# Routing stage of a two-layer transformer: an earlier logit maximum, counts by TensorE, and the slot comparison as six passes

**Trace summary.** One profiled execution on the slowest core, in us unless ns is written; L12 is line 12 of the kernel. 1 busy time (PEld: TensorE's weight loads), 2 busy tenths in 40 slices (PEclk: granted clock), 3 DMA queues, 4 the chain that ended last, 5 costly groups with the idle time before them and its releaser, 6 DMA issues.

```text
span 2141.6 us, 26952 instructions
## 1 busy us (share of the span) xinstructions
PE 1969.6 (92%) x9242; PEld 1227.2 (57%) x9242; DVE 1147.0 (54%) x2915; ACT 975.9 (46%) x2244; POOL 968.8 (45%) x777
## 2 busy tenths in 40 slices
PE   7899999999999999999999898899999998689994
PEld 4555555555565545556555455555555555668883
DVE  4454546555454654546555655555555555844445
ACT  3453444445354444535455445445454444423331
POOL 0434344453524345354434344434544340667772
PEclk9999999999999999999999999999999998999997
DMA  6300000000000000000000000000000000358996
GB/s 236 118 1 0 23 1 28 1 23 1 12 12 0 23 0 23 1 0 21 4 1 1 1 1 1 1 1 1 1 1 1 1 16 20 107 150 232 240 239 162
DMA packets 51059, 91.19 MB, mean 43 GB/s; under 512 B 9968, under 2 KB 36592, under 8 KB 50416
## 3 DMA queue, kind: packets, MB, share of 16 engines
q1 hardware_dynamic: 38640, 72.72, 10.2%
q0 software_dynamic: 12288, 16.79, 4.2%
HBM read 72.32 MB, written 17.17 MB: 42 GB/s over the span
## 4 chain that ended last, share of the span: by engine, by line
PE 80%; DVE 13%; ACT 3%; issue 2%; DMA 1%; DVEq 0%; SPq 0%; ACTq 0%
PE sco L560 20%; PE ps L655 11%; PE ps L669 11%; PE ps L692 7%; PE ps L673 6%; PE ps L544 6%; PE sco L794 4%; PE ps L546 3%; PE sco L812 2%; DVE Ss L1113 2%; PE ps L801 1%; PE ps L802 1%; DVE rtv L1113 1%; ACT big L851 1%; DVE big L1346 1%
## 5 line engine op out<-in xcount | busy, mean ns | idle before, releaser
L1439 POOL TENSOR_TENSOR rtv<-big,att 128x512 f32<-128x512 f32 (+1 forms) x135 | 171.6, 1271 | 807.9 <-ACT big L863 803.5
L655 PEld LDWEIGHTS ps<-ident,big 128*128 128x128 f32 x2304 | 273.6, 142 | 216.4 <-issue 155.8
L655 PE MATMUL ps<-ident,big 128*128 128x128 f32 x2304 | 330.3, 277 | 38.6 <-DVE big L1125 9.8
L851 ACT ACTIVATE big<-rtv,nmax 128x128 f32<-128x128 f32 (+7 forms) x256 | 198.2, 774 | 301.7 <-DVE nmax L1113 301.6
L1234 DVE COPY PTs<-ps 128x512 f32<-128x512 f32 x216 | 148.9, 689 | 330.1 <-PE ps L655 329.5
L669 PE MATMUL ps<-PTs,vbig 128*128 128x512 f32 x576 | 296.2, 605 | 14.4 <-DVE PTs L1234 13.6
L560 PE MATMUL sco<-hT,big 128*128 128x512 f32 (+3 forms) x768 | 294.6, 502 | 0.2
L851 ACT ACTIVATE big<-Ss,nmax 128x128 f32<-128x128 f32 (+7 forms) x256 | 197.9, 773 | 167.0 <-DVE nmax L1113 166.0
L1113 DVE CUSTOM_DVE_ANT_0 rtv<-sco,rtv 128x128 f32<-128x128 f32 (+7 forms) x256 | 192.8, 753 | 91.8 <-PE sco L560 88.4
L1113 DVE CUSTOM_DVE_ANT_0 Ss<-sco,rtv 128x128 f32<-128x128 f32 (+7 forms) x256 | 191.8, 749 | 64.1 <-PE sco L560 51.7
L692 PE MATMUL ps<-att,OTs 128*128 128x256 f32 x768 | 192.1, 387 | 14.1 <-DVE OTs L1240 7.0
(11 more groups left out here) (233 smaller groups left out, 2852.7 us busy)
## 6 DMA issues: line engine op xcount, KB each, us to landing
att<-in_we SPq DMA_DIRECT2D x64, 496.0 KB, 3.9
att<-in_wq SPq DMA_DIRECT2D x8, 640.0 KB, 4.0
routed_sum<-rinvw SPq DMA_DIRECT2D x2, 2176.0 KB, 11.8
att<-in_wo SPq DMA_DIRECT2D x8, 512.0 KB, 4.9
vbig<-routed_sum SPq DMA_DIRECT2D x8, 512.0 KB, 7.0
att<-in_we SPq DMA_DIRECT2D x64, 48.0 KB, 4.7
X<-in_x SPq DMA_DIRECT2D x2, 1024.0 KB, 15.0
att<-in_rope SPq DMA_DIRECT2D x2, 1024.0 KB, 6.8
```

The lines of the kernel that those rows point to most:

```text
L655: last_ = tr(ptp[c % 2][:, h * P:(h + 1) * P], Pr[:, i % 2, h, j * P:(j + 1) * P], ident[:])
L851: af(Pr[:, i % 2, j, 0:(i + 1) * P], Ss[c % 2][:, 0:(i + 1) * P], ACT.Exp, scale=-1.0, bias=nmax[:, c % 2:c % 2 + 1], accum_out=rsum[:, i ...
L1439: gp.tensor_tensor(r[lo:P, 0, :], q[lo:P], rope[lo:P, 0, w], ALU.mult).then_inc(s["ropem"], 1)
```

**Starting point.**

- median of 3 runs: 2146.34 us (2141.35 to 2146.53)
- the profiled execution: 2143.39 us, span 2141.6 us
- PE busy: 1969.6 us (92%)
- DVE busy: 1147.0 us (54%)
- ACT busy: 975.9 us (46%)
- POOL busy: 968.8 us (45%)
- chain that ended last, by engine: PE 80%, DVE 13%, ACT 3%

**Task.**

```python
logits = xf @ gate_w.T                       # 2048 tokens x 64 experts
scores = jax.nn.softmax(logits, axis=-1)
gate_vals, idx = jax.lax.top_k(scores, TOPK) # TOPK = 6
fe = idx.reshape(-1)
ft = jnp.repeat(jnp.arange(N), TOPK)
onehot = (fe[:, None] == jnp.arange(E)[None, :]).astype(jnp.int32)
pos = jnp.take_along_axis(jnp.cumsum(onehot, axis=0) - 1, fe[:, None], axis=1)[:, 0]
keep = pos < CAPACITY                        # CAPACITY = 128
buf = jnp.full((E, CAPACITY), N, dtype=jnp.int32)
buf = buf.at[fe, pos].set(ft.astype(jnp.int32), mode='drop')
xe = xpad[buf]                               # then the experts, weighted by gate_vals
```

**Patch.** The logit maximum of the next tile is computed before the slot comparison of the tile behind, no longer at the head of a tile's own routing. The token numbers in `pv` are written once for all 16 tiles, which now have a place each. The choices of all tiles so far are counted by TensorE into `total`, which ScalarE copies to `counts`; one product with the identity adds them to the positions, and GpSimd's running sum `seen` is gone. The slot comparison, one operation over 768 elements of a row, becomes six of 128, each with the choice's position as the scalar of the row.

```diff
+        counts = big[:, 704:704 + E]
         lmax, lsum, lrec = big[:, 7100:7102], big[:, 7102:7104], big[:, 7104:7106]
-        pv = big[:, 7106:7130].rearrange("p (u k c) -> p u k c", u=2, k=TOPK)
-        seen = big[:, 12544:12928].bitcast(BF16).rearrange("p (u k e) -> p u k e", u=2, k=TOPK)
+        pv = big[:, 512:704].rearrange("p (t k c) -> p t k c", t=NT, k=TOPK)
...
+        total = sco[0][:, 0:E]
...
@@ -730,13 +732,16 @@
                     pe.wait_ge(s_place, 2 * t - 1)
                 for k in range(TOPK):
                     last = mm(posb[:, 0:E], trib[:], oh[:, t % 4, k, :], start=(k == 0), stop=(t == 0 and k == TOPK - 1))
-                if t >= 2:
-                    pe.wait_ge(s_seen, t - 1)
                 if t:
-                    earlier = oh[:, 0] if t == 1 else seen[:, t % 2]
+                    pe.wait_ge(s_cnt, t)
+                    last = mm(posb[:, 0:E], ident[:], counts, start=False, stop=True)
+                last.then_inc(s_pos, 1)
+                if t + 1 < NT:
                     for k in range(TOPK):
-                        last = mm(posb[:, 0:E], onesb[:], earlier[:, k, :], start=False, stop=(k == TOPK - 1))
-                last.then_inc(s_pos, 1)
+                        last = mm(total, onesb[:], oh[:, t % 4, k, :], start=(k == 0), stop=(t == 0 and k == TOPK - 1))
+                    if t:
+                        last = mm(total, ident[:], counts, start=False, stop=True)
+                    last.then_inc(s_tot, 1)
 
             def slot_sums(t, u):
 
@@ -1024,6 +1029,10 @@
                 act.wait_ge(s_hst[u], t // 2 * 16 + 16)
                 af(hrow[:, u, :], OTp[:, u * M:(u + 1) * M], ACT.Copy).then_inc(s_hrow, 1)
 
+            def counted(t):
+                act.wait_ge(s_tot, t + 1)
+                af(counts, total, ACT.Copy).then_inc(s_cnt, 1)
...
                     row_normalised(t + 2)
                 stored_row(t)
+                if t:
+                    counted(t - 1)
...
+            link(ve.tensor_scalar(pv[:, :, :, 0], tokid[:].unsqueeze(2).to_broadcast([P, NT, TOPK]), 1.0, None, ALU.add))
             choices = [P, TOPK, E]
+
+            def logit_maximum(t, u):
+                v.wait_ge(s_lg, t + 1)
+                ve.tensor_reduce(lmax[:, u:u + 1], mis[:, 0:E], AX.X, ALU.max, negate=True).then_inc(s_lm, 1)
 
             def route(t, u):
 
                 def link(n):
                     v.wait_ge(s_rc, t * 5 + n)
-                v.wait_ge(s_lg, t + 1)
-                ve.tensor_reduce(lmax[:, u:u + 1], mis[:, 0:E], AX.X, ALU.max, negate=True).then_inc(s_lm, 1)
                 v.wait_ge(s_ex, t + 2)
                 ve.max(top8[:, u, :], prob[:, u, :]).then_inc(s_rc, 1)
                 ve.reciprocal(lrec[:, u:u + 1], lsum[:, u:u + 1]).then_inc(s_rc, 1)
                 link(1)
                 ve.max_index(idx8[:, u, :], top8[:, u, :], prob[:, u, :]).then_inc(s_rc, 1)
-                v.wait_ge(s_val, t + 1)
                 link(2)
-                ve.tensor_scalar(pv[:, u, :, 1], top8[:, u, 0:TOPK], lrec[:, u:u + 1], None, ALU.mult)
-                ve.tensor_scalar(pv[:, u, :, 0], tokid[:, t:t + 1].to_broadcast([P, TOPK]), 1.0, None, ALU.add).then_inc(s_rc, 1)
+                ve.tensor_scalar(pv[:, t, :, 1], top8[:, u, 0:TOPK], lrec[:, u:u + 1], None, ALU.mult).then_inc(s_rc, 1)
                 link(3)
                 ve.tensor_copy(idxf[:, u, :], idx8[:, u, :]).then_inc(s_rc, 1)
                 link(5)
                 if t >= 4:
                     v.wait_ge(s_pos, t - 2)
-                    v.wait_ge(s_seen, t - 4)
+                    v.wait_ge(s_tot, t - 3)
+                    v.wait_ge(s_val, t - 1)
                 ve.tensor_tensor(oh[:, t % 4], iota[:, 0:E].unsqueeze(1).to_broadcast(choices),
                                  idxf[:, u, 0:TOPK].unsqueeze(2).to_broadcast(choices), ALU.is_equal).then_inc(s_oh, 1)
 
@@ -1340,20 +1353,30 @@
                 ve.tensor_tensor(ohm, oh[:, t % 4], posb[:, 0:E].unsqueeze(1).to_broadcast(choices), ALU.mult).then_inc(s_place, 1)
                 v.wait_ge(s_place, t * 2 + 1)
                 ve.tensor_reduce(posk[:, u, :], ohm, AX.X, ALU.add).then_inc(s_place, 1)
+
+
+            def place_one_hot(t, u):
+
                 v.wait_ge(s_place, t * 2 + 2)
-                wide = [P, TOPK, CAP]
                 v.wait_ge(s_tbl, t + 1)
-                ve.tensor_tensor(PO[:, u], iota[:].unsqueeze(1).to_broadcast(wide),
-                                 posk[:, u, :].unsqueeze(2).to_broadcast(wide), ALU.is_equal).then_inc(s_po, 1)
+                for k in range(TOPK):
+                    last = ve.tensor_scalar(PO[:, u, k, :], iota[:], posk[:, u, k:k + 1], None, ALU.is_equal)
+                last.then_inc(s_po, 1)
 
             def ffn_tile(t, u, behind):
                 route(t, u)
                 if behind >= 1:
                     place(t - 1, 1 - u)
-
+                if t + 1 < NT:
+                    logit_maximum(t + 1, 1 - u)
+                if behind >= 1:
+                    place_one_hot(t - 1, 1 - u)
+
+            logit_maximum(0, 0)
             for t in range(NT):
                 ffn_tile(t, t % 2, min(t, 2))
             place(NT - 1, 1)
+            place_one_hot(NT - 1, 1)
             v.wait_ge(s_tbl, NT + 2)
             ve.tensor_copy(slots.rearrange("p c e -> p (c e)"), sumb[:, 0:2 * E]).then_inc(s_slot, 1)
...
                 pool.wait_ge(s_oh, t + 1)
                 pool.wait_ge(s_tbl, t + 1)
                 gp.tensor_tensor(VAL[:, u], oh[:, t % 4].unsqueeze(2).to_broadcast(wide),
-                                 pv[:, u].unsqueeze(3).to_broadcast(wide), ALU.mult).then_inc(s_val, 1)
-                if 1 <= t < NT - 1:
-                    pool.wait_ge(s_pos, t)
-                    if t >= 2:
-                        pool.wait_ge(s_seen, t - 1)
-                    gp.tensor_tensor(seen[:, 1 - u], oh[:, 0] if t == 1 else seen[:, u], oh[:, t % 4], ALU.add).then_inc(s_seen, 1)
+                                 pv[:, t].unsqueeze(3).to_broadcast(wide), ALU.mult).then_inc(s_val, 1)
```

More of the change, by code:

```diff
@@ L359, in program @@
             sem("shared_hidden"), sem("shared_out"), sem("shared_out_copied"))
-        s_lm, s_ex, s_rc, s_oh, s_seen, s_pos, s_po, s_val, s_tbl, s_slot = (
-            sem("logit_maxima"), sem("router_exps"), sem("router_chain"), sem("choices_one_hot"), sem("choices_seen"),
+        s_lm, s_ex, s_rc, s_oh, s_pos, s_po, s_val, s_tbl, s_slot = (
+            sem("logit_maxima"), sem("router_exps"), sem("router_chain"), sem("choices_one_hot"),
             sem("positions"), sem("positions_one_hot"), sem("choice_values"), sem("slot_products"), sem("slots_summed"))
         s_place = sem("place_chain")
+        s_tot, s_cnt = sem("choices_counted"), sem("choice_counts_copied")
         s_pad, s_zero, s_tok = sem("dram_set"), sem("zero_tile"), sem("token_ids")
```

**Estimate beforehand.** VectorE was taken to pace routing, with TensorE limiting the gain: 3.7 to 3.8 us a tile, 0.6 to 0.7 us less, 16 times, about 10 us. Predicted 2136.5 us, range 2131 to 2143 us.

**Effect.**

| | before | after |
|---|---|---|
| median of 20 runs | 2143.39 us | 2146.68 us |
| span of the profiled execution | 2141.6 us | 2144.1 us |

What follows compares the result with a forecast made beforehand.

Steps and rivals of the forecast that it cites:

- the term of the comparison: VectorE's slot comparison in routing: 1.31 us on average before, 0.8 to 1.2 us as six passes, 0.1 to 0.5 us gained.
- The round trip over ScalarE: VectorE's 0.47 us idle per routing tile awaiting ScalarE's exponentials: covered by the comparison, about 0.45 us a tile gained.
- The token-number write: Write of 0.17 us in each routing tile, overlapping its neighbours: its removal frees about 0.1 us.
- The six passes: Slot comparison on VectorE: one pass of 128 at 0.13 to 0.20 us, six at 0.8 to 1.2 us.
- may hold up the first ones: GpSimd's `VAL` now overlaps the six passes on VectorE and may delay the first ones; no size given.
- way to the other side: Six fixed-cost passes behind `VAL`, 0.35 us each: comparison 2.1 us, kernel about 2150 us; slower by over 0.3%: chance 0.04.
- GpSimd's sum: GpSimd's 1.62 us running sum in routing: off the path, its removal only makes the neighbours quieter.
- TensorE was expected to hold a tile: TensorE's slot products, other work and identity products take 3.3 us and waits, so a tile takes 3.7 to 3.8 us.
- The new products: TensorE's identity products in each routing tile: about 0.3 us added to the 1.4 us beside the slot products.
- the expert stage would move forward whole: Expert stage starts at the table's end and keeps TensorE busy throughout, so it moves forward whole; no separate size.

**Why the prediction was wrong.**

The forecast was 2136.5 us, about 10 us less than the 2146.34 us that three runs of the kernel before had given. Over 20 runs each the kernel before took 2143.39 us and the changed one 2146.68 us, 3.3 us more, so the change itself was missed by 13 us. The main cause is that VectorE's slot comparison stands still until GpSimd's `VAL` operation beside it has ended, and that the change made the two overlap for longer. The comparison with its hold grew from 1.28 to 1.89 us a tile, which took back 0.61 of the 0.67 us that the rest of the change had won: a tile went from 4.40 to 4.34 us, where 3.7 to 3.8 us had been forecast. The step that failed is the term of the comparison: 0.1 to 0.5 us gained a tile were foreseen, 0.61 us were lost, 0.36 us of it by a longer hold (0.83 for 0.47 us) and 0.25 us as the price of six operations for one.

The hold explains why the gain did not come. That the kernel became slower was decided at the end of the routing stage and behind it. The two profiled executions differ by 2.5 us, and the stretches add up to that:

| | before | after | difference |
|---|---|---|---|
| attention, up to the first MAX8 | 1813.11 us | 1810.93 us | -2.2 us |
| first MAX8 to the last | 65.79 us | 64.95 us | -0.8 us |
| last MAX8 to the gather's start | 8.67 us | 11.21 us | +2.5 us |
| gather's start to TensorE's last expert product | 224.4 us | 226.6 us | +2.2 us |
| from there to the end | 29.7 us | 30.5 us | +0.8 us |

The first row is chance as far as the traces tell: the change does not touch attention, and the kernel before with six passes and nothing else had its first MAX8 at 1811.28 us. The last row is not explained: over the kernels run here that stretch took 29.7 to 32.6 us.

- The round trip over ScalarE, hidden by taking the maximum ahead, was foreseen at 0.45 us a tile. Right: VectorE's idle 0.47 us is gone, and the time from the maximum's start to the start of what follows it on VectorE (MAX8 before, the comparison after) fell from 0.68 to 0.14 us.
- The token-number write was foreseen at 0.1 us. Right: from the start of MAX8 to the start of the one-hot rows it went from 0.87 to 0.78 us.
- The six passes were foreseen at 0.8 to 1.2 us, sized from a copy of 256 columns that took 0.29 us. This is the step that failed. Six passes with GpSimd idle took 1.26 us in the last tile, where the one operation took 0.96 us, so they were dearer even there (0.21 us each, 0.13 to 0.20 us estimated), and beside `VAL` they took 1.89 us, 0.83 us of it held. With one operation in the changed kernel the comparison took 1.64 us and a tile 4.09 us: 0.25 us is the price of six operations for one, and the other 0.36 us is the longer hold.
- That `VAL` "may hold up the first ones" was said, but given no price in the sum, and it was the larger part of what was lost. The forecast's way to the other side, six passes behind `VAL` at 2.1 us in all, came nearest to the 1.89 us measured. A comparison of 2.13 us in the trace before, 1.32 us of hold and 0.81 us of work, showed the hold already. The hold grew because `VAL` started 1.10 us after the start of the one-hot rows and not 0.64 us after it: its buffer comes free only with the slot products, which start when the comparison ends and take 1.6 us, and with the round trip gone less time lies between them and the next one-hot rows. The comparison itself moved by only 0.10 us against them. With a third buffer for `VAL`, so that GpSimd need not wait for the slot products, and the six passes kept, a tile took 3.88 us and the kernel 2136.24 us against 2142.38 us before, 0.9974 of it. With both the third buffer and one operation a tile took 3.63 us and the kernel 2133.89 us against 2142.62 us, 0.996 of it: 8.7 of the about 10 us that had been forecast.
- GpSimd's sum was called off the path, with its going worth a little quiet. Too little: in the kernel before with the six passes and nothing else changed, they waited for `VAL` and for the sum and took 2.20 us in some tiles and up to 3.22 us in others, and the kernel 2165.95 us against 2142.38 us. Without the sum the passes took 1.89 us.
- TensorE was expected to hold a tile at 3.7 to 3.8 us. Not so: with the third buffer and one operation a tile went down to 3.63 us, and in the steady tiles VectorE did not wait for TensorE. The new products were sized a little low: the products behind the slot products took 1.85 us in place of 1.41 us, 0.44 us more, not 0.3 us.
- That the expert stage would move forward whole failed in a second, smaller way. The steady tiles gained 0.06 us each, but the last two comparisons took 2.27 and 1.26 us against 1.28 and 0.96 us, 1.3 us more together. `VAL` of the last tile ran until 1879.52 us, so the hold on the first of the two was 1.21 us. TensorE had stood idle for 2.22 us ahead of the last slot products but one, and in the profile its granted clock was at the lower level (1.2 of 2.4 GHz) from about 1882 to 1899 us: the last twelve products took 2.95 us in place of 1.62 us, and the expert stage 226.6 us in place of 224.4 us. Rows after, and the second comparison from the end before:

```profile
1878.31 2.27 DVE L1363 TENSOR_SCALAR big<-big 128x128 f32<-128x128 f32 x6
...
1880.63 1.70 PE L751 MATMUL sco<-big 128*128 128x128 f32 x12 [2.22 <-DVE big L1363]
...
1881.66 1.26 DVE L1363 TENSOR_SCALAR big<-big 128x128 f32<-128x128 f32 x6
```

```profile
1881.41 1.28 DVE L1346 TENSOR_TENSOR big<-big 128x768 f32<-128x768 f32 x1
```

With extra products of TensorE in the gaps, in the changed kernel, the last twelve products took 1.62 us and the expert stage 224.3 us, but the kernel's ratio was 1.0012 against 1.0016 with overlapping intervals. Of the changed kernel's 20 runs 16 had a mean granted clock of 0.978 or less and a median of 2147.0 us, the other four 2142.5 us, about the time of the kernel before. That points to the clock as a large part of the 3.3 us, but no run isolates it, so its share stays open.

The Trainium skill, in "SBUF — State Buffer", section "Who interferes with whom", says that VectorE and GpSimd share one port pair, that a VectorE operation with two SBUF inputs (against a GpSimd operation that reads SBUF), or a `tensor_scalar` in a two-port mode, contends with GpSimd for it, and that whoever issues first has it for the whole instruction. These traces agree: in the profile after, GpSimd's instruction ended at 1853.19 and the second pass started at 1853.20, and for the single operation hold and work add up to the measured time to within 0.01 us. That the passes ran in a two-port mode is not shown, only that they were held. In the kernel before with only the six passes, `VAL` and the first pass of a tile started 0.01 us apart, the pass first by the record, and it was the pass that waited; the recorded starts do not settle the order as closely as that. The Trainium skill's page "VectorE: DVE Perf Modes", section "The TRN2 errata — SBUF-src ops pay a fixed extra latency per instruction", says that many small tiles pay a fixed cost each that one large tile pays once. The 1.26 us of six passes against 0.96 us of one operation, both with GpSimd idle, are in line with it, though the two are not the same kind of operation.

**What to carry to other kernels.**

Price a VectorE operation like this comparison by what GpSimd does at that very moment, not by its mean: if GpSimd's instruction was running when it started, subtract the time until that instruction ended from the duration, and what is left is the work. A reordering that shifts such an operation shifts it against GpSimd's too, so draw both engines over one cycle of the loop; a buffer more for GpSimd's output, which lets it start early, was worth 0.46 us a tile here, more than the 0.25 us between six passes and one operation.

**What the runs showed of the hardware that was not expected.**

- The hold is exact enough to compute with. The work behind it is read off one tile of each form: 1.28 - 0.47 = 0.81 us for one operation, 1.89 - 0.83 = 1.06 us for six passes. With these, other tiles come out in this kernel and in its variants: 1.32 + 0.81 = 2.13 us, 0.82 + 0.81 = 1.63 us (measured 1.64), 0.37 + 0.81 = 1.18 us (measured 1.19), 0.37 + 1.06 = 1.43 us (measured 1.42), 1.21 + 1.06 = 2.27 us. Behind a hold the work is shorter than with GpSimd idle, 0.81 for 0.96 us and 1.06 for 1.26 us.
- Cutting one operation into six gives the other engine a place to get in. GpSimd's sum took 1.62 us behind one long comparison and 0.91 us between the passes, and the passes paid for it: 2.20 us or more where they take 1.89 us beside `VAL` alone with a longer hold.
- Not every operation is held: in the kernel before, the multiply by positions (one input in PSUM) took 0.55 us with `VAL` beside it and 0.54 us in the last tile without.
